# The normalised input of blocks 2 to 15 turned by VectorE in 32 by 32 squares and placed by transfers

## The edit

From block 2 on (BY_PE = 2 blocks are still turned by TensorE) the next block is turned in two steps. First 16 transfers, issued by SyncE (`swap_squares`), move the 32 by 32 squares of the normalised x to the place they have in the transposed block, each square still unturned, into a new buffer xb: for each of the 4 groups tq of 32 tokens and the 4 groups fq of 32 channels one transfer reads 32 partitions, 16 pieces (t, c) of 32 floats (128 bytes) in each, and writes as much. So a block is 16 transfers of 64 KB, each of 512 pieces of 128 bytes. Then VectorE turns every square where it lies and writes the bank bT (`turn_squares`, one instruction of 128 x 512 for each c). From there on ScalarE and VectorE split the bank into high and low parts as before.

`swap_squares(i)` waits for the norm of block i (`norm_out`) and for the last `turn_squares` of block i - 1 (`turned`), since xb is a single buffer. `turn_squares(i, 0)` waits for all 16 transfers (`xb_in`), and so does `load_x(i + 2)`. In SyncE's queue the 16 transfers stand ahead of the store of xs of the block in work.

The places in the steps move with it. In blocks from i = 1 on, VectorE does `turn_squares(i + 1, c)` at m = 1, 2, 4, 5 and its `turn(i + 1, c)` at m = 2, 3, 5, 6; `stats(i + 2)` moves to m = 0, 1, 2 and `norm(i + 2)` to m = 4 (three tiles) and m = 5 (the last). ScalarE's `turn` goes to m = 2, 3, 5, 6 too and `keep` to m = 3, 4, 6, 7. VectorE's work on the experts' weights moves from m = 5 to m = 7. GpSimd's semaphore `ve_first` is merged into `rs_first`, and s2c_raw is laid over the buffer es1 to make room for xb (1 buffer of 128 x 2048 floats).

```diff
--- before.py
+++ after.py
@@ -27,6 +27,8 @@
 NJ = NE * EC
 HEADS, HD = 32, 16
 HG = P // HD
+SQ = P // 32
+BY_PE = 2
 LN_EPS = 1e-5
 DEN_EPS = 1e-15
 VW = 2 * P + 2
@@ -174,7 +176,6 @@
 
     split("A", "enc", [P, KC, HID])
     put("A", "s2c", [P, HC, P], F32R)
-    put("A", "s2c_raw", [P, HC, P])
     for i in range(2):
         put("ABbe", f"xs{i}", [P, 2, KC, BLK], F32R)
     split("ABbe", "wk", [P, KC, DIM])
@@ -183,6 +184,7 @@
     put("AB", "lg", [P, TT, NE])
     for i in range(2):
         put("A", f"x{i}", [P, NT, DIM])
+    put("A", "xb", [P, NT * KC, P])
     for i in range(2):
         put("A", f"xt{i}", [P, KC, BLK])
     put("A", "sp_t", [P, 2, BLK])
@@ -203,7 +205,8 @@
     for i in range(2):
         put("A", f"e1_raw{i}", [P, EH])
         put("A", f"e2_raw{i}", [P, EC, MOE])
-        put("A", f"es{i}", [P, 2 * EH + 2], F32R)
+        at = put("A", f"es{i}", [P, 2 * EH + 2], F32R)
+    m["s2c_raw"] = nc.alloc_sbuf_tensor_at("s2c_raw", [P, HC, P], F32, offset=at)
 
 
     split("beC", "wp", [P, KC, DIM])
@@ -328,10 +331,22 @@
         @block.sync
         def _(sp):
             def load_x(i):
-                if i >= 2:
+                if i >= 2 + BY_PE:
+                    sp.wait_ge(S["xb_in"], 16 * SQ * SQ * (i - 1 - BY_PE))
+                elif i >= 2:
                     sp.wait_ge(S["turned"], (i - 2) * KC + KC)
                 sp.dma_start(x[i % 2][:, :, :], d["x"][i * NT:(i + 1) * NT, :, :].rearrange("t p c -> p t c"))\
                     .then_inc(S[f"x_in{i % 2}"], 16)
+
+            def swap_squares(i):
+                sp.wait_ge(S["norm_out"], i * NT + NT)
+                if i > BY_PE:
+                    sp.wait_ge(S["turned"], i * KC)
+                for tq in range(SQ):
+                    tokens = x[i % 2][tq * 32:(tq + 1) * 32, :, :].rearrange("p t (c f n) -> p (t c) f n", c=KC, f=SQ)
+                    for fq in range(SQ):
+                        sp.dma_start(T["xb"][fq * 32:(fq + 1) * 32, :, tq * 32:(tq + 1) * 32], tokens[:, :, fq, :])\
+                            .then_inc(S["xb_in"], 16)
 
             def load_expert(e):
                 if e >= 2:
@@ -362,6 +377,8 @@
             for i in range(NB):
                 if i + 2 < NB:
                     load_x(i + 2)
+                if BY_PE <= i + 1 < NB:
+                    swap_squares(i + 1)
                 sp.wait_ge(S["xl_out"], i * KC + KC)
                 sp.dma_start(d["xs"][i], f32(xs[i % 2][:, :, :, :])).then_inc(S[f"xs_stored{i % 2}"], 16)
                 if i in IN_PAIRS:
@@ -417,8 +434,8 @@
                 o, last = slice(t, t + 1), t == NT - 1
                 pool.wait_ge(S["mv_out"], t + 1)
                 pool.tensor_tensor(T["ve"][:, o], T["mv"][:, t, 1:2], T["eps"][:, o], ALU.add)\
-                    .then_inc(S["ve_out" if last else "ve_first"], 1)
-                pool.wait_ge(S["ve_out" if last else "ve_first"], 1 if last else t + 1)
+                    .then_inc(S["ve_out" if last else "rs_first"], 1)
+                pool.wait_ge(S["ve_out" if last else "rs_first"], 1 if last else 2 * t + 1)
                 pool.tensor_tensor(T["rs"][:, o], T["ve"][:, o], T["half_down"][:, o], ALU.pow)\
                     .then_inc(S["rs_out" if last else "rs_first"], 1)
             norm(1)
@@ -498,13 +515,12 @@
             for i in range(NB):
                 for m in range(HC):
                     encode(i, m)
-                    if m == 0 and i:
-                        keep(i, KC - 1)
-                    if i + 1 < NB:
-                        if i == 0 and m > 4:
-                            keep(1, m - 5)
-                        elif i and m in (2, 4, 6):
-                            keep(i + 1, m // 2 - 1)
+                    if i == 0 and m > 4:
+                        keep(1, m - 5)
+                    if i == 1 and m == 0:
+                        keep(1, KC - 1)
+                    if i and i + 1 < NB and m in (4, 7):
+                        keep(i + 1, 1 if m == 4 else 3)
                     if m == 1 and i:
                         content(i - 1)
                     if m == 3 and i:
@@ -515,8 +531,10 @@
                     if i + 1 < NB:
                         if i == 0 and m >= 4:
                             turn(1, m - 4)
-                        elif i and m % 2:
-                            turn(i + 1, m // 2)
+                        elif i and m in (2, 3, 5, 6):
+                            turn(i + 1, m - 2 - m // 5)
+                            if m in (3, 6):
+                                keep(i + 1, m // 3 * 2 - 2)
                     if 1 <= i <= 8 and m == 6:
                         n, c = KV[i - 1]
                         act.wait_ge(S[n + "_in"], 16)
@@ -614,11 +632,8 @@
                         router(i - 1)
                     if m == 5 and i:
                         logits(i - 1)
-                    if i + 1 < NB:
-                        if i == 0 and m >= 4:
-                            turn(1, m - 4)
-                        elif i and m % 2:
-                            turn(i + 1, m // 2)
+                    if i == 0 and m >= 4:
+                        turn(1, m - 4)
             content(NB - 1, HC - 2)
             pe.wait_ge(S["wl_out"], KC + 1 + 2 * KC)
             pe.wait_ge(S["sp_out"], NB * HC)
@@ -648,12 +663,21 @@
 
             def norm(i, t):
                 if i == 0 and t < NT - 1:
-                    dve.wait_ge(S["rs_first"], t + 1)
+                    dve.wait_ge(S["rs_first"], 2 * t + 2)
                 else:
                     dve.wait_ge(S["rs_out"], i + 1)
                 dve.wait_ge(S["mv_out"], i * NT + (NT if i else t + 1))
                 dve.tensor_scalar(x[i % 2][:, t, :], x[i % 2][:, t, :], T["mv"][:, t, 0:1], T["rs"][:, t:t + 1],
                                   ALU.subtract, ALU.mult).then_inc(S["norm_out"], 1)
+
+            def turn_squares(i, c):
+                n = i * KC + c
+                if c == 0:
+                    dve.wait_ge(S["xb_in"], 16 * SQ * SQ * (i + 1 - BY_PE))
+                dve.wait_ge(S["xl_out"], n - 1)
+                wait(dve, S["xt_out"], sum(k // KC in IN_PAIRS for k in range(n - 1)))
+                dve.transpose(bT[c % 2][:, :].rearrange("p (t n) -> p t n", t=NT),
+                              T["xb"][:, :, :].rearrange("p (t c) n -> p c t n", c=KC)[:, c, :, :]).then_inc(S["turned"], 1)
 
             def turn(i, c):
                 dve.wait_ge(S["xh_out"], i * KC + c + 1)
@@ -760,26 +784,29 @@
                         router(i - 1)
                     if m == 6 and i:
                         logits(i - 1)
-                    if i + 1 < NB:
-                        if i == 0 and m >= 4:
-                            turn(1, m - 4)
-                        elif i and m % 2:
-                            turn(i + 1, m // 2)
-                    if i + 2 < NB:
-                        if m == 2:
-                            stats(i + 2, 0)
-                        if m == 3:
-                            stats(i + 2, 1)
-                        if m == 4:
-                            stats(i + 2, 2)
-                            stats(i + 2, 3)
-                        if m >= 5:
-                            for t in ((0,), (1, 2), (3,))[m - 5]:
-                                norm(i + 2, t)
+                    if i == 0 and m >= 4:
+                        turn(1, m - 4)
+                    if i == 0 and 2 <= m <= 4:
+                        for t in ((0,), (1,), (2, 3))[m - 2]:
+                            stats(2, t)
+                    if i == 0 and m >= 5:
+                        for t in ((0,), (1, 2), (3,))[m - 5]:
+                            norm(2, t)
+                    if i and i + 1 < NB:
+                        if m in (1, 2, 4, 5):
+                            turn_squares(i + 1, m - 1 - m // 4)
+                    if i and i + 2 < NB:
+                        for t in ((0, 1), (2,), (3,), (), (), (), (), ())[m]:
+                            stats(i + 2, t)
+                        for t in ((), (), (), (), (0, 1, 2), (3,), (), ())[m]:
+                            norm(i + 2, t)
+                    if i and i + 1 < NB:
+                        if m in (2, 3, 5, 6):
+                            turn(i + 1, m - 2 - m // 5)
                     if 1 <= i <= 8 and m == 7:
                         n, c = KV[i - 1]
                         weights(n, c, KC + 1 + i)
-                    if i >= 8 and m == 5:
+                    if i >= 8 and m == 7:
                         e = i - 8
                         raw1, raw2, es, es2 = expert(e)
                         dve.wait_ge(S["esh_out"], 2 * e + 2)
```

## The program it belongs to

```python
xn = layernorm(x)
# branch 1: linear attention, 32 heads of 16
q, k, v = relu(xn @ qkv_w.T)
y1 = proj(((v,1)^T k) q / (sum + 1e-15)) + proj_b
# branch 2: encoder, router, mixture of 8 experts (top 2), decoder
spikes = sigmoid(xn @ enc_w + enc_b)            # 512 -> 1024
cont   = spikes @ s2c_w + s2c_b                 # 1024 -> 64
logits = relu(cont @ r_w1 + r_b1) @ r_w2 + r_b2 # 64 -> 8
...                                             # experts, decoder, layernorm
out = x + y1 + y2
```

## Where the time went without the edit

| | before |
|---|---|
| median of 3 runs | 1861.84 us (1861.66 to 1862.93) |
| the profiled execution, its own time | 1862.4 us |
| its span in the profile | 1860.7 us |
| mean granted clock of TensorE | 0.999 |
| TensorE busy | 1827.6 us, 98% |
| VectorE busy | 1249.8 us, 67% |
| ScalarE busy | 813.6 us, 44% |
| DMA queue of SyncE, share of 16 engines | 35.7% |

### Its profile

One profiled execution on the slowest core, in us unless ns is written; L12 is line 12 of the kernel. 1 busy time (PEld: TensorE's weight loads), 2 busy tenths in 40 slices (PEclk: granted clock), 3 DMA queues, 4 the chain that ended last, 5 costly groups with the idle time before them and its releaser, 6 DMA issues. The chain is left out here.

```text
span 1860.7 us, 25358 instructions
## 1 busy us (share of the span) xinstructions
PE 1827.6 (98%) x8756; PEld 1513.3 (81%) x8756; DVE 1249.8 (67%) x2389; ACT 813.6 (44%) x1421; POOL 408.3 (22%) x467
## 2 busy tenths in 40 slices
PE   7999999999999999999999999999999999999998
PEld 5888888888788888887787788888888888888886
DVE  6555565564578888884898655666666666666666
ACT  4555555554223444433787433333333333333333
POOL 2000000000004555520000233322222222233331
PEclk9999999999999999999999999999999999999999
DMA  5653425443224444432789531222222222222211
GB/s 221 237 204 127 198 77 224 185 164 133 75 101 173 152 153 153 153 123 84 225 249 283 155 114 52 70 78 96 96 96 97 96 97 95 79 80 90 92 52 68
DMA packets 105678, 246.42 MB, mean 132 GB/s; under 512 B 29696, under 2 KB 53328, under 8 KB 97872
## 3 DMA queue, kind: packets, MB, share of 16 engines
q1 hardware_dynamic: 97280, 236.23, 35.7%
q0 software_dynamic: 8272, 8.57, 1.7%
HBM read 161.13 MB, written 83.63 MB: 132 GB/s over the span
## 5 line engine op out<-in xcount | busy, mean ns | idle before, releaser
L672 DVE TENSOR_TENSOR spl<-sp_t,sph 128x512 fp32r<-128x512 f32 x128 | 88.6, 692 | 195.2 <-ACT sph L472 195.2
L125 PE MATMUL AB_E<-xs,enc_h 128*128 128x512 f32 x512 | 207.4, 405 | 1.2 <-DVE xs L660 1.1
L1983 PE MATMUL D_D<-dec_h,rateh 128*128 128x512 f32 x512 | 200.5, 392 | 2.2 <-DVE ratel L2091 2.2
L127 PE MATMUL AB_E<-xs,enc_h 128*128 128x512 f32 x512 | 200.3, 391 | 0.0
L126 PE MATMUL AB_E<-xs,enc_l 128*128 128x512 f32 x512 | 199.9, 390 | 0.0
L1984 PE MATMUL D_D<-dec_l,rateh 128*128 128x512 f32 x512 | 199.8, 390 | 0.0
L1985 PE MATMUL D_D<-dec_h,ratel 128*128 128x512 f32 x512 | 199.4, 389 | 0.0
L468 ACT ACTIVATE sp_t<-AB_E,cols 128x512 f32<-128x512 f32 x128 | 88.2, 689 | 201.6 <-PE AB_E L127 198.8
L1125 POOL DMA_INDIRECT slots_scratch<-ctok,idx x128 | 131.3, 1026 | 194.8 <-DVE part L1443 168.9
L1826 POOL DMA_INDIRECT ga<-eo_scratch,idx x64 | 66.4, 1038 | 482.3 <-DVE ratel L2091 466.0
L1882 ACT ACTIVATE rate<-D_Y,cols 128x512 f32<-128x512 f32 x128 | 88.1, 688 | 117.9 <-PE D_Y L1964 117.9
(11 more groups left out here) (433 smaller groups left out, 4737.4 us busy)
## 6 DMA issues: line engine op xcount, KB each, us to landing
xs_scratch<-xs SPq DMA_DIRECT2D x16, 2048.0 KB, 8.8
xsd<-xs_scratch SPq DMA_DIRECT2D x15, 2048.0 KB, 7.8
xs<-xs_scratch SPq DMA_DIRECT2D x14, 2048.0 KB, 8.2
wt<-ew_scratch SPq DMA_DIRECT2D x39, 513.0 KB, 3.9
xd<-in_x SPq DMA_DIRECT2D x16, 1024.0 KB, 5.4
out_y<-out SPq DMA_DIRECT2D x64, 256.0 KB, 2.0
x<-in_x SPq DMA_DIRECT2D x15, 1024.0 KB, 5.7
xf_scratch<-xt SPq DMA_DIRECT2D x12, 1024.0 KB, 8.4
```

What stands on the lines that cost most here:

```text
L125: pe.matmul(out, w_hi, x_hi, start=start, stop=False)
L127: return pe.matmul(out, w_hi, x_lo, start=False, stop=stop)
L672: dve.tensor_tensor(T["spl"][:, n % 3, :], T["sp_t"][:, m % 2, :], f32(T["sph"][:, n % 3, :]), ALU.subtract)\
L1983: pe.matmul(bD[t][:, :], rateh[:, n % 3, o], T["dec_h"][:, k, :], start=(k == 0), stop=False)
```

## On the chip

The kernel now needs 0.94% less time.

| | before | after |
|---|---|---|
| median | 1861.75 us (4 runs) | 1844.47 us (1843.41 to 1845.3, 4 runs) |
| ratio to before | | 0.9906, 95% interval 0.9889 to 0.9923 |
| span of the profiled execution | 1860.7 us | 1843.6 us |
| mean granted clock | 0.999 | 0.996 |

A forecast was written before the change was run, and what follows sets the result against it. TensorE's stream was taken to bound the front, then the loop of transfers (18.5 us) plus VectorE's list (11.7 us): 14 D - 237.7 us gives +21 us, 1883 us as a median, range 1838 to 1930 us.

The forecast's parts named there:

- What TensorE loses: TensorE in the front: the turns at steps 1, 3, 5 and 7 go, 1.64 us per block, 23 us over 14 blocks.
- What VectorE gains in work: VectorE: four `turn_squares` of 128 x 512 per block at 0.61 us each, bounds 0.42 and 0.72.
- The new wait and the list: VectorE waits for the 16 transfers; its work from `turn_squares` to the next release takes 11.7 us, bounding the block with the transfers.
- D: Time from the release (norm and last `turn_squares` done) to the landing of all 16 transfers; forecast 18.5 us.
- what ScalarE adds in the expert blocks: Blocks from 8 on: ScalarE's two expert copies at step 4 can add half a microsecond to VectorE's 11.7 us of work.
- How long the 16 transfers take: SyncE's queue: 1.05 us per transfer, from a back-to-back pair of gt loads from DRAM; 18.5 us from release to landing.
- the edge: The transfers are hidden only if release to landing is under 27.26 - 11.7 = 15.6 us.
- the sum's own formula: Release to landing is 2.7 us, plus 15 times the price per transfer, plus 0.1 us for SyncE's wake-up.
- the transfers hide: Rival: release to landing under 15.6 us, TensorE's 23 us come out whole, 1839 us, some 1840 with first block; chance 0.24.
- The low bound: SyncE's queue: 16 transfers at the pitch of one issue, 0.57 us, giving 11.4 us from release to landing.
- The Trainium skill's: Rule that SBUF to SBUF transfers don't pay for small descriptors: 78% of the link, an estimate of 3 us per block.
- What I costed at nothing: Other moves only fill VectorE's idle time; `load_x`, waiting for the 16, has most of a block to land.

The follow-up runs named there:

- e3_eight_more: The changed kernel with 8 further transfers of 512 pieces of 128 bytes behind the 16 of each block, on the same semaphore: 1898.56 us.
- e6_four_more_split: The changed kernel with the zero fill cut in 13 parts and 4 further transfers of 512 pieces per block: 1855.0 us, ratio 0.9962.
- e7_norm_late: The changed kernel with the zero fill cut in 13 parts and the norm of block i + 2 back at steps 5, 6 and 7: 1850.19 us.
- e4_shapes: The changed kernel with six transfers each of six kinds, 512 pieces each, behind the front's last waits with empty queues; executed once, 1878.08 us.

## Looking back

### Why the prediction was wrong, point by point

- **What TensorE loses: right in kind, 0.21 us (11%) too small.** 1.64 us per block were forecast, 1.85 measured. I had counted each turn up to the second matmul behind it. But steps without a turn of their own got shorter too: step 0, behind the turn of step 7, took 3.38 us before and 3.17 after, and step 2, 3.29 and 3.17; steps 4 and 6 did not change. The term is 4 x 0.46 us.
- **What VectorE gains in work: right**, 0.63 us for 0.61.
- **The new wait and the list: right.** D + list is what bounds a block in `e3_eight_more`, `e6_four_more_split` and `e7_norm_late`, with 11.4 to 11.65 us for the 11.7 of the sum, and what ScalarE adds in the expert blocks (0.3 us for the half microsecond).
- **How long the 16 transfers take: this step failed.** It took 1.05 us each where 0.67 was measured. D came out as 13.0 us in block 1 and 12.2 in block 2, where VectorE did wait for the transfers, and not as 18.5; the edge was 15.6. Of the 6.3 us between 18.5 and 12.2, 5.7 are the price (15 x 0.38); the rest is the time from an issue to its landing, 2.1 us where the gt rows had given 2.7. With 0.67 the sum's own formula gives D = 2.7 + 10.1 + 0.1 = 12.9 us and the rival *the transfers hide*, at 1839 to 1840 us. I had the price from one pair and took the two landings 1.02 us apart as a second witness. They were the same event: what is issued 0.5 us late lands 0.5 us late. And the row with 39 such issues showed a median of 0.52 and a longest of 1.55 us, which says that an issue can be late for a reason of its own; I didn't look which. With the price the direction fell as well: a loop that was to be 3 us above the block lay below it.
- **The low bound was off too**: 0.57 us, an issue and a gap, is not reached; back to back 512 pieces need 0.67. That a row of issues is slower than one alone was right, by 0.1 us instead of 0.5.
- **The Trainium skill's** "DMA: Bandwidth & Descriptors", section "Why small descriptors are slow (HBM only)", was right in its direction, that small pieces from SBUF to SBUF are not dear: the kinds of 128 and 256 bytes are issued alike in `e4_shapes`. Its figure of 78% is for a 1 MB remote DMA, and the estimate of 3 us per block that I worked out from it was not seen, as the issues need 10.7 us.
- **What I costed at nothing and wasn't**: `load_x` now stands behind the 16, and both behind the fill. I had written that it has most of a block to land. Behind the fill, at 87.66 us, it hadn't (it landed at 111.39), and 7.4 us of a gain of 25 went there. The kernel's text had that transfer in SyncE's block 2 (the slots' zeros), and I never asked what stands behind it in the queue.
- **How it adds up**, by the starts of block 15 in the two profiled executions, 449.22 and 432.95 us: -1.86 in block 2, 11 x -1.85 in blocks 4 to 14, +5.2 in block 3, -0.7 in block 1, +1.4 up to the start of block 1, sum -16.3 us. Of the 1.4, 1.0 lies before the first encoder matmul, a stretch that differs as much between executions (12.9 to 14.4 us over the runs).

The chances gave 0.24 to the case that came. Its 1840 us plus the fill's 7 would have been 1847; the 3 us to the measured time are about what the turns' further 0.2 us in 14 blocks make. So that its 1840 lies near the measured 1844.5 is partly luck: two errors of opposite sign.

### What to carry to other kernels

A price taken from one pair of instructions is a bound and no price: look at the same instruction's other times (median and longest), and ask of an outlier what else ran in it, the queues of instruction loads included. When a step is hidden, write down the loop that it closes (its own time plus the list of work to its next start) and compare that with the block of the bound engine; below it the wait costs nothing even if it is there; above it every microsecond counts in full, once what the bound engine can run ahead is used up (here a block at 28.09 us was still absorbed). And of a queue into which something urgent is put, list everything that stands ahead of it once, in the whole program: here a fill of 5 MB in one block took 7 us, and cutting it in 13 parts gave them back.

### What the runs showed of the hardware that I had not expected

- 512 pieces of 128 bytes cost SyncE's queue as much as 512 of 256 bytes, 0.6 to 0.7 us of issue and most often 0.67 to 0.70 us from start to start in a row, in any of five kinds; a kind with rows of x in DRAM as its source 0.51 and 0.55 (`e4_shapes`).
- VectorE's transpose of 32 by 32 squares, float32, 128 x 512 out of SBUF into a bank, takes 0.72 us, with 0.63 us to the start of the next instruction.
- An issue behind a transfer of 4992 pieces was held for 15.19 us (87.66 to 102.85); the pieces ahead moved from 92.4 to 107.8 us, at 386 GB/s in the middle of it.
- In a wait of TensorE of 3.9 us in block 3 the granted clock fell to 1.2 GHz and stayed there for 6.8 us; in `e6_four_more_split` it fell in a wait of 3.5 us (block 1) and stayed at 2.4 GHz through three of 3.0 to 3.3 us (blocks 11 to 13); in `e7_norm_late` TensorE's waits for the low parts between 100 and 430 us, nine in all, up to 1.6 us ahead of a matmul and 2.0 ahead of a weight load, left it at 2.4 GHz.
